# A graph-network kernel: three lots of a sort's scatters move from beside one stage to beside three later ones

**Profile.** The page is one execution under the profiler, slowest core; times in us unless marked ns, Lnnn a source line. Parts: engine busy times, 40 slices in busy tenths (PEclk is TensorE's granted clock), DMA queues, the critical chain, the costliest instruction groups (busy, mean ns, idle before and its releaser), DMA issues. The chain is left out here.

```text
span 5127.2 us, 73473 instructions
## 1 busy us (share of the span) xinstructions
PE 2794.3 (54%) x17919; PEld 2271.4 (44%) x17920; DVE 3737.8 (73%) x6918; ACT 1684.0 (33%) x5068; POOL 3478.0 (68%) x3350
## 2 busy tenths in 40 slices
PE   4566298845555555377753445465544354555543
PEld 1355266534454444254642445354433253544443
DVE  6566344447777777435665899999996799999997
ACT  0266100001111111100001465665643446556563
POOL 4688666577777777455527777777754777777771
PEclk7677599856666666687886555555555565665655
DMA  4600297167777777600012212222112222222210
GB/s 48 146 1 1 68 193 158 29 178 215 229 213 214 216 217 212 195 23 4 2 20 67 53 43 53 52 52 53 43 23 61 46 54 48 52 53 47 53 35 16
DMA packets 481592, 446.76 MB, mean 87 GB/s; under 512 B 123994, under 2 KB 428445, under 8 KB 480940
## 3 DMA queue, kind: packets, MB, share of 16 engines
q1 hardware_dynamic: 226490, 202.24, 15.1%
q0 software_dynamic: 116768, 136.51, 11.8%
q10 hardware_dynamic: 138066, 104.78, 8.2%
HBM read 306.93 MB, written 136.34 MB: 86 GB/s over the span
## 5 line engine op out<-in xcount | busy, mean ns | idle before, releaser
L2448 POOL DMA_INDIRECT tg<-tab_d,tail_ids x1632 | 1700.0, 1042 | 531.8 <-issue 496.5
L2481 PE MATMUL acc<-msg,sum_hot 128*96 128x65 f32 x3264 | 547.0, 366 | 803.5 <-ACT msg L2555 656.1
L1630 POOL DMA_INDIRECT xg<-tab_d,src_i x784 | 770.0, 982 | 245.6 <-issue 236.4
L2481 PEld LDWEIGHTS acc<-msg,sum_hot 128*96 128x96 f32 x3264 | 529.4, 279 | 819.7 <-issue 819.7
L2473 PE MATMUL hr<-near_table,near_hot 128*128 x4896 | 635.0, 275 | 329.6 <-ACT pr L2528 236.7
L2473 PEld LDWEIGHTS hr<-near_table,near_hot 128*128 128x128 f16 x4896 | 502.3, 108 | 463.7 <-issue 357.1
L474 POOL DMA_INDIRECT sorted_edges_d<-place_batch x294 | 296.9, 1010 | 248.9 <-DMA place_batch<-place_queue_d 104.9
L2528 ACT ACTIVATE pr<-hr 128x396 f32<-128x396 f32 x576 | 271.9, 480 | 426.6 <-PE hr L2473 423.5
L2542 ACT ACTIVATE msg<-tg,coef_b 128x64 f32<-128x64 f32 x1632 | 398.4, 335 | 2.6 <-DVEq L2962 2.6
L1644 PE MATMUL hq<-ex,sameU 128*128 128x128 f32 x1568 | 274.2, 355 | 219.7 <-DVEq L1748 189.5
L2779 DVE TENSOR_REDUCE scal<-prod 128x17 f32<-128x1088 f32 x288 | 370.5, 1286 | 9.8
(11 more groups left out here) (509 smaller groups left out, 5862.4 us busy)
## 6 DMA issues: line engine op xcount, KB each, us to landing
spread_d<-zeros ACTq DMA_DIRECT2D x56, 896.0 KB
ex<-spread_d SPq DMA_DIRECT2D x112, 448.0 KB, 5.7
msg_d<-back ACTq DMA_DIRECT2D x112, 448.0 KB
near_hot<-head_row_d SPq DMA_DIRECT2D x96, 408.0 KB
tg<-tab_d,tail_ids POOLq DMA_INDIRECT x1632, 2.5
idsU<-dst_short_d SPq DMA_DIRECT2D x112, 224.0 KB, 6.6
pairs_d<-pair_m SPq DMA_DIRECT2D x3, 4800.0 KB
pair_m<-pairs_d SPq DMA_DIRECT2D x3, 4800.0 KB, 19.8
```

The costliest lines, as they stand in the source:

```text
L1630: l.eng.indirect_dma_start(xg[j.c % ROWS][:, half * H + k, :], None, K.tab1, bass.IndirectOffsetOnAxis(ap=src_i[:, t:t + 1], axis=0)).then ...
L2448: e.indirect_dma_start(tg[:, u % TAILS * GQ + k, :], None, K.tab3, bass.IndirectOffsetOnAxis(ap=K.tail_ids[:, u * GQ + k:u * GQ + k + 1], ...
L2481: ins = e.matmul(sums[:, bass.ds(at[k], D + 1)], sum_hot[u % 2][:, k, :], msg[u % QN][:, k, :], start=False, stop=False, skip_group_check= ...
```

**Old kernel.**

| | us |
|---|---|
| median of 3 runs | 5121.06 (5120.07 to 5121.86) |
| the profiled execution, its own time | 5129.24 |
| its span in the trace | 5127.2 |
| POOL busy over the span | 3478.0 (68%) |
| VectorE (DVE) busy over the span | 3737.8 (73%) |

**Task.**

```python
edge_index = jnp.stack([src, dst])
x = _layernorm(x + _L0_gnn_ref(x, edge_index, 4))             # 4 normalised hops: segment_sum(w * x[row], col)
x = _layernorm(x + _L1_gnn_ref(x, src, dst, ...))             # edge MLP, messages, sum and max by node
x = _layernorm(x + _L2_gnn_ref(x, edge_index, ...))           # 3 convolutions: segment_sum((h @ W)[src] * norm, dst) + b
x = _layernorm(x + _L3_gnn_ref(x, relation_emb, edge_index, edge_type_33))  # 2 hops that sum by src ("head")
```

**Modification.** The build gets 14 lots and no longer 17. The products of layer 2 get 5, 6 and 5 lots and no longer 4, 5 and 4; the other stages keep their number, with lot numbers shifted. In the products the pace is looser by two groups (`ahead=2`), and the size of a group, `(BATCH * lots + 12) // 13`, becomes 6, 7 and 6 where it was 5, 6 and 5.

```diff
-HELD = (3, 35)
-HELD_BUILD = 17
+HELD = (3, 32)
+HELD_BUILD = 14
...
-def place_batches(l, K, first, count, pace=None, stored=BATCH, held=None):
+def place_batches(l, K, first, count, pace=None, stored=BATCH, held=None, ahead=0):
...
-            if pace is not None and done and done % stored == 0:
-                l.eng.wait_ge(pace, done // stored)
+            if pace is not None and done % stored == 0 and done // stored > ahead:
+                l.eng.wait_ge(pace, done // stored - ahead)
                 l.eng.sem_inc(l.sink, 1)
...
-                place_batches(l, self.K, *batches, full[0], (BATCH * batches[1] + NB // 2) // (NB // 2 + 1))
+                place_batches(l, self.K, *batches, full[0], (BATCH * batches[1] + NB // 2) // (NB // 2 + 1), ahead=2)
...
-                l.eng.dma_start(held[:, :, :, :], self.K.queue[20:38, :, :, :].rearrange("n p two k -> p n two k")).then_inc(held_in, 16)
+                l.eng.dma_start(held[:, :, :, :], self.K.queue[17:35, :, :, :].rearrange("n p two k -> p n two k")).then_inc(held_in, 16)
...
-                place_batches(l, self.K, 20, 18, full[0], 5, (held, held_in))
+                place_batches(l, self.K, 17, 18, full[0], 5, (held, held_in))
...
-        conv(x, B2[:, :, R], B1[:, :, L], narrow, (39, 4), beside_first)
+        conv(x, B2[:, :, R], B1[:, :, L], narrow, (36, 5), beside_first)
...
-        conv(B1, B2, B2, broad, (45, 5), beside_second)
+        conv(B1, B2, B2, broad, (43, 6), beside_second)
...
-            A.product(scaled(B2[:, :, L], B2[:, :, R]), apart, B2[:, :, R], narrow, gathered, (52, 4), unrolled=True)
+            A.product(scaled(B2[:, :, L], B2[:, :, R]), apart, B2[:, :, R], narrow, gathered, (51, 5), unrolled=True)
```

More of the change, by code:

```diff
@@ L1903, in gpsimd @@
         def gpsimd(l):
-            place_batches(l, K, 38, 1)
+            place_batches(l, K, 35, 1)
         def sync(l):
-            queue_batches(l, K, 38, 1)
+            queue_batches(l, K, 35, 1)
             pairs.load(l, LOADS // 2, LOADS)
@@ L2006, in vector @@
                 v.wait_ge(l.sem, l.done())
-            dense(nc, K, [first, beside], room, vector, batches=(43, 2))
-        conv(B1, B2, B2, broad, (45, 5), beside_second)
+            dense(nc, K, [first, beside], room, vector, batches=(41, 2))
+        conv(B1, B2, B2, broad, (43, 6), beside_second)
         with ExitStack() as late:
@@ L2029, in vector @@
                         drained(l, d, F + m, B2[:, :, L])
-                dense(nc, K, [first, beside, second], room, vector, batches=(50, 2))
+                dense(nc, K, [first, beside, second], room, vector, batches=(49, 2))
             def gathered(l, b):
```

**Effect.** Faster: a run takes 0.98% less time than it did.

| | before | after |
|---|---|---|
| median of 6 runs each, us | 5122.06 (5120.07 to 5129.04) | 5071.39 (5067.26 to 5077.6) |
| the profiled execution, us | 5129.24 | 5077.34 |
| its span, us | 5127.2 | 5075.6 |

The ratio of after to before is 0.9902, with a 95% interval of 0.9889 to 0.9914: the change takes about 50 us away.

The account below looks back on a forecast made before the run. The prediction took GpSimd's scatters alone to set the end of the build, with the products still not ended by GpSimd. Its sum was 5121 - 53 + 1 = 5069 us, range 5062 to 5076.

Parts of the forecast that it names:

- 42 scatters at 1.263 us are 53 us, the rest ends at about 559 us, still behind ScalarE by some 10 us.: End of the build: taking 42 scatters off GpSimd's tail saves 53 us; the 196 left end at about 559 us.
- So all of it comes off the path.: End of the build: GpSimd still finishes some 10 us behind ScalarE, so the whole 53 us is gained.
- The three products take the 42 for nothing, charged with 0 to 4 us.: Layer 2 products, 14 more scatters each: none makes GpSimd last; 0 to 4 us charged for lot-load waits and contention.
- With the looser pace the scatters run nearly back to back.: Layer 2 products: 1.26 us per scatter, 88 us for 70 in the first, 106 us for 84 in the second.
- The strongest way to the other side: all scatters in the products run 1.70 us apart, 60 us late in all.: Products at the contended rate: some 20 us late each, ending at 5128 us; slower by over 0.2% given 0.02.

**Why the prediction was right, and where its margins were thin.**

The main cause of the measured outcome: GpSimd alone set the end of the build of the count matrix. Its closing drain ended at 613.9 us, 64 us after ScalarE's (549.5), and the 42 scatters taken away there were all part of that tail. With them gone the drain ends at 559.6, and the build is 52.1 us shorter (348.9 us from its first vector work to the hops, 401.0 before); the whole kernel went from 5122.1 to 5071.4 us.

- *42 scatters at 1.263 us are 53 us, the rest ends at about 559 us, still behind ScalarE by some 10 us.* The 53 us are right, by GpSimd's closing drain, which sets the stage's end: counted from the first vector work of the build it ended 52.1 us earlier in the kernel after. In a second pair of traces, in which both builds begin at 205.4 us, the kernel with the lots moved (and the pace as before) and the one with the lots in place and only the pace loosened drained GpSimd at 553.3 and 606.2, 52.9 us apart. That the rest ends at 559 holds in part by luck: the prediction read the end from the last scatter's record, which ended at 552.7, some 6 us before the forecast (2.2 of them because the build began earlier), and the drain, which it did not count, ended 6.9 us behind that record, where it was 1.8 us before. The two misses nearly cancel; why the gap grew, no run shows. By the drains GpSimd was 12.4 us behind ScalarE.
- *So all of it comes off the path.* Right, and it is a matter of who is last. With 14 more scatters moved out of the build, into the hops, GpSimd's drain came another 19.3 us earlier than in the kernel that had the lots moved and the old pace, on the same chip, but the hops only 12.8, because ScalarE's drain was then the last. Two rivals fall with this run: that each scatter taken out saves its own time wherever GpSimd stands (it would have been 18 to 19 us), and that less contention speeds up the build's own work (from its first vector work to ScalarE's drain it took 335.4 to 335.5 us in every kernel that was run).
- *The three products take the 42 for nothing, charged with 0 to 4 us.* Right in the sum: the lead over the kernel before was 51.6 us when the first product began and 51.6 when the third was over. The margins were mis-sized. The prediction had GpSimd done at about 2280 against 2289.5 in the first product and at 2611 against 2621.3 in the third, 10 us ahead in both (its own sums, 2190.1 + 88 and 2520.7 + 88, give 2278 and 2609, 11 to 12 us ahead); the drains show 5.1 and 1.7 us. The scatters took what was forecast, by their records: 89 us from the first to the end of the last in the first product and in the third (forecast 88), and 113 in the second (forecast 106 and 7 more). What was not counted is GpSimd's closing drain behind them, which ends 5.8 and 9.7 us later in the first and the third.
- *"With the looser pace the scatters run nearly back to back."* Right, and it mattered more than the prediction said. With the lots moved and the strict pace put back, GpSimd's drain was behind the vector engine's in all three products, by 0.3, 5.0 and 3.0 us, and the kernel took 5077.8 us, a ratio of 0.9911 to the kernel before. With the looser pace and the lots in place there was no difference (1.0002, interval 0.9992 to 1.0012). So the pace is worth nothing alone and some 8 us by those three waits together with the lots; this rests on the traces, since the ratios with either pace (0.9911 and 0.9902) have intervals that overlap.
- *The strongest way to the other side: all scatters in the products run 1.70 us apart, 60 us late in all.* Did not come. In the kernel after, the 39 scatters from 2179 us to the end of the first product took 958 ns in the median and 962 at most. They are slower beside the split at the start of a product (the vector work that casts a 32-bit tile into 16-bit parts), most of all the first 14 of the 84 in the second, and beside the build's vector work:

```profile
L474 POOL DMA_INDIRECT sorted_edges_d<-place_batch x39: 954/958/962, 2179.4 to 2227.3; - x39
```

```profile
L474 POOL DMA_INDIRECT sorted_edges_d<-place_batch x14: 1105/1408/1527, 2292.0 to 2314.5; - x14
```

```profile
L474 POOL DMA_INDIRECT sorted_edges_d<-parts x187: 954/1429/2578, 215.7 to 538.7; - x187
```

The three fences are of the kernel after (duration in ns min/median/max, first and last start): the third holds the scatters beside the build up to its last vector work. The Trainium skill's page "DMA: Bandwidth & Descriptors", section "SWDGE vs HWDGE vs iDMA", says that GpSimd writes the descriptors of its DMAs into rings in SBUF, from which the vector engine's two-port modes lock it out. The trace shows scatters that are slower beside vector work, 1429 ns in the median beside the build's on half-precision tiles and 1408 ns beside the split of 32-bit tiles, against 958 ns; in which mode the vector engine ran there, and so whether that lock is the reason, no run shows.

The hops start 54.3 us earlier and the execution is 51.6 us shorter. Of the 54.3 us, 2.2 were there before the build began (in the five traces it begins between 205.0 and 214.0 us), and 2.7 are lost behind the hops, most of them in the edge loop of layer 1, whose gathers took 1007.6 us from first to last start before and 1010.5 after; in the three further kernels that were run, which leave that loop alone too, it took 1008.2, 1009.7 and 1005.7 us. Both are as large as the spread of the same work between executions and are not put down to the change. The medians, of runs that spread over 9 to 10 us, lie 50.7 us apart.

**What to carry to other kernels.**

Work hidden beside a stage is free only up to the moment at which the stage's next slowest engine is done; read the end of each engine there, price only the tail that sticks out, and stop moving work once another engine is last. Read that end from the queue's closing drain, not from the last record of work. When more work is packed into a host stage, its pacing has to leave room at the end: here the same lots cost some 8 us, by the traces, with a pace that held the last group back until the eleventh pair of columns.

**What the runs showed of the hardware that was not expected.**

GpSimd's DRAIN at the end of a stage ends later than the records of its work suggest. It ended 1.8 us after the last scatter's record in the build before, 6.9 after the one in the build after, and 4.6 to 9.7 us after it in the products. In the third product of the kernel before, a single scatter, which had waited for the columns, was followed by this:

```profile
2606.23 0.96 POOL L474 DMA_INDIRECT sorted_edges_d<-place_batch  x1 [1.32 <-PE aggps L963]
```

```profile
L130 POOLq DRAIN  x1: 10895/10895/10895, 2606.0 to 2606.0; - x1
```

The scatter's record ends at 2607.2, the drain at 2616.9, 9.7 us later, so a backlog that shows in the records is not the reason. Nor does the trace show data still landing: between 2609.0 and 2616.9 us, and between 554.0 and 559.6 at the end of the build after, it holds no packet of any DMA queue. What GpSimd does in that time, no run here shows; it was not tested. The drains of the vector engine and ScalarE at the same ends of stages took 8 to 17 ns. The Trainium skill's page "VectorE: DVE Perf Modes", section "The DRAIN you can't avoid", tells of drains of about 12 ns at the start and end of a kernel, on all five engines; on GpSimd, at the ends of the build and of the products, the traces show 5.8 to 26.1 us, though part of that passes while scatters still run.
